# Weight splits moved from GpSimd to VectorE, first product's columns ahead of W2's, and layer 3's last normalisation moved one step on

## What was changed

GpSimd no longer makes low parts of weights; VectorE makes them, each part ahead of its columns. The first graph's first product is done per part as W1 is split, for two thirds of the columns, and the last third, which holds the attention columns, when those are there. Before the first step VectorE now works on W1 and one part of W2; the other parts of W2 come in step 0, W3's in steps 1 and 2. The loads are put in another order. In every step, layer 3's Newton steps for 1/sqrt, the last normalisation and the store move to the next step, the Newton steps ahead of the low part of x1 on VectorE and the normalisation between layer 3's score and its exponential on ScalarE. There is one step more. Parts of the diff that only delete the old places are cut.

```diff
-    STEPS = B + 4
+    STEPS = B + 5
...
@@ -295,31 +296,33 @@
                 back2(i - 2, r - 2)
                 load_adj(i + 2, r + 2)
                 load_xt(i + 2, r + 2)
+                store_res(i - 5, r - 5)
                 columns1(i, r)
                 back1(i, r)
                 load_x(i, r)
                 if is_step(i, 0):
-                    load_part(PARTS3[1])
+                    for u in PARTS3:
+                        load_part(u)
                 columns3(i - 3, r - 3)
                 back3(i - 3, r - 3)
-                store_res(i - 4, r - 4)
 
             load_xt(0, 0)
+            sp.dma_start(a1_rows[0][:, :], rows(a_src1.rearrange("h f -> (h f)"), HF)).then_inc(vectors1_in, 16)
             load_part(0)
-            sp.dma_start(a1_rows[0][:, :], rows(a_src1.rearrange("h f -> (h f)"), HF)).then_inc(vectors1_in, 16)
             sp.dma_start(a1_rows[1][:, :], rows(a_dst1.rearrange("h f -> (h f)"), HF)).then_inc(vectors1_in, 16)
             for u in PARTS1[1:]:
                 load_part(u)
+            sp.dma_start(b1_rows[:, 0:HF], rows(b1, HF)).then_inc(bias1_in, 16)
             sp.dma_start(a2_rows[:, 0, :], rows(a_src2.rearrange("h f -> (h f)"), D)).then_inc(vectors2_in, 16)
             sp.dma_start(a2_rows[:, 1, :], rows(a_dst2.rearrange("h f -> (h f)"), D)).then_inc(vectors2_in, 16)
-            sp.dma_start(b1_rows[:, 0:HF], rows(b1, HF)).then_inc(bias_in, 16)
-            sp.dma_start(b2_rows[:, :], rows(b2, D)).then_inc(bias_in, 16)
             load_adj(0, 0)
+            load_xt(1, 1)
             load_adj(1, 1)
-            load_xt(1, 1)
+            load_part(PARTS2[0])
+            sp.dma_start(b2_rows[:, :], rows(b2, D)).then_inc(bias2_in, 16)
             sp.dma_start(a3_rows[:, :, :].rearrange("p a b -> p (a b)"),
                          rows(a3.rearrange("f o -> (f o)"), 2 * D)).then_inc(vectors3_in, 16)
-            for u in (*PARTS2, PARTS3[0]):
+            for u in PARTS2[1:]:
                 load_part(u)
             run(sp, step)
             for c in range(2):
@@ -343,20 +346,33 @@
                 c = r % 2
                 if not live(g):
                     return
+
+                def columns(k, chunks):
+                    return split_matmul(
+                        [wide[:, ch, 0:C1P] for ch in chunks], k, KT1,
+                        (xt_hi[:, c, k * P:(k + 1) * P], xt_lo[:, c, k * P:(k + 1) * P]),
+                        (lambda n: w1_hi[:, k, chunks[n] * C1P:(chunks[n] + 1) * C1P],
+                         lambda n: w1_lo[:, k, chunks[n] * C1P:(chunks[n] + 1) * C1P]))
+
                 if kts[0] == 0:
-                    if isinstance(g, int) and g == 0:
-                        wait_weight(pe, PARTS1)
                     wait(pe, xt_hi_s, g)
                     wait(pe, xt_lo_s, g)
                     wait(pe, xl_s, g - 1)
                     wait(pe, wh_lo_s, g - 4)
                     wait(pe, p2_lo_s, g - 3)
-                for k in kts:
-                    mm = split_matmul(
-                        [wide[:, ch, 0:C1P] for ch in range(3)], k, KT1,
-                        (xt_hi[:, c, k * P:(k + 1) * P], xt_lo[:, c, k * P:(k + 1) * P]),
-                        (lambda ch: w1_hi[:, k, ch * C1P:(ch + 1) * C1P],
-                         lambda ch: w1_lo[:, k, ch * C1P:(ch + 1) * C1P]))
+                if is_step(g, 0):
+
+                    for k in kts:
+                        pe.wait_ge(w_hi_made, k + 1)
+                        pe.wait_ge(w_lo_made, k + 1)
+                        mm = columns(k, (0, 1))
+                    if kts[-1] == KT1 - 1:
+                        wait_weight(pe, PARTS1)
+                        for k in range(KT1):
+                            mm = columns(k, (2,))
+                else:
+                    for k in kts:
+                        mm = columns(k, (0, 1, 2))
                 if kts[-1] == KT1 - 1:
                     mm.then_inc(xw1_s, 1)
 
@@ -660,9 +676,14 @@
 
             def step(i, r):
                 x2_halves(i - 2)
+                if is_step(i, 1):
+                    attention_hi(PARTS2)
                 x1_halves(i - 3)
+                if is_step(i, 3):
+                    attention_hi(PARTS3)
                 xt_halves(i + 1, r + 1)
                 leaky3(i - 4)
+                normalise3(i - 5, r - 5)
                 exp3(i - 4)
                 p3_halves(i - 4)
                 p1_halves(i - 1)
@@ -671,19 +692,16 @@
                 leaky_out3(i - 4)
                 elu_exp(i - 1, 0)
                 elu_exp(i - 1, 1)
-                if is_step(i, 0):
-                    attention_hi(PARTS2)
                 xl_halves(i)
                 root_guess(i - 4, ln3, mv3_s, lnv3_s, guess3_s)
                 ht_halves(i - 1, 0)
                 p2_halves(i - 2)
                 ht_halves(i - 1, 1)
                 wh_halves(i - 3)
-                normalise3(i - 4, r - 4)
                 if is_step(i, 0):
-                    weight_hi(PARTS3[1:])
+                    weight_hi(PARTS2[3:])
                 if is_step(i, 1):
-                    attention_hi(PARTS3)
+                    weight_hi(PARTS3)
                 leaky1(i)
                 root_guess(i - 2, ln2, mv2_s, lnv2_s, guess2_s)
                 exp1(i, [0, 1])
@@ -692,13 +710,25 @@
 
             xt_halves(0, 0)
             weight_hi(PARTS1)
+            weight_hi(PARTS2[:1])
             attention_hi(PARTS1)
-            weight_hi(PARTS2)
-            weight_hi(PARTS3[:1])
+            weight_hi(PARTS2[1:3])
             run(act, step)
 
         @block.vector
         def _(dve):
+            def weight_lo(us):
+                for u in us:
+                    (_, cols, hi, lo, *_), kt, n, _src, raw, _before, _done = parts[u]
+                    dve.wait_ge(w_hi_made, u + 1)
+                    dve.tensor_tensor(lo[:, kt:kt + n, 0:cols], raw, hi[:, kt:kt + n, 0:cols],
+                                      ALU.subtract).then_inc(w_lo_made, 1)
+
+            def attention_lo(us):
+                number, cols, hi, lo, wa, _vectors = parts[us[0]][0]
+                dve.wait_ge(wa_hi_made, number)
+                dve.tensor_tensor(lo[:, :, cols:], wa[:, :, :], hi[:, :, cols:], ALU.subtract).then_inc(wa_lo_made, 1)
+
             def attention_columns(us, vectors_in):
                 dve.wait_ge(vectors_in, 16 if vectors_in is vectors3_in else 2 * 16)
                 for u in us:
...
@@ -851,7 +880,10 @@
                 att_h(i - 2, r - 2)
                 denominator(i - 1, den1, rden1, p1_s, H, p1_n_s, rden1_s)
                 x2_rest(i - 2)
+                newton(i - 5, ln3, guess3_s, step3_s, factor3_s, rstd3_s, nmr3_s, res_s)
                 x1_rest(i - 3)
+                if is_step(i, 3):
+                    attention_lo(PARTS3)
                 negative_max(i - 4, e3[:, :], nmax3[:, :], e3_s, nmax3_s, p3_s, 1)
                 denominator(i - 4, den3, rden3, p3_s, 1, p3_lo_s, rden3_s)
                 p3_rest(i - 4)
@@ -864,28 +896,41 @@
                 statistics(i - 4, ln3, y3, y3_s, bn3_s, mv3_s)
                 elu(i - 1, 1)
                 if is_step(i, 0):
-                    attention_columns(PARTS2[3:], vectors2_in)
-                if is_step(i, 0):
-                    attention_columns(PARTS3[:1], vectors3_in)
+                    weight_lo(PARTS2[1:3])
+                    attention_columns(PARTS2[1:3], vectors2_in)
                 if is_step(i, 1):
-                    attention_columns(PARTS3[1:], vectors3_in)
-                newton(i - 4, ln3, guess3_s, step3_s, factor3_s, rstd3_s, nmr3_s, res_s)
+                    attention_lo(PARTS2)
                 ht_rest(i - 1, 0)
                 p2_rest(i - 2)
                 att_wh(i - 3, r - 3)
                 ht_rest(i - 1, 1)
                 wh_rest(i - 3)
+                if is_step(i, 1):
+                    weight_lo(PARTS3[:1])
+                    attention_columns(PARTS3[:1], vectors3_in)
+                if is_step(i, 2):
+                    weight_lo(PARTS3[1:])
+                    attention_columns(PARTS3[1:], vectors3_in)
+                    dve.wait_ge(product_made, products_through(PARTS3[-1]))
                 residual2(i - 2, r - 2)
                 statistics(i - 2, ln2, y2, y2_s, bn2_s, mv2_s)
                 negative_max(i, e1[:, :, :], nmax1[:, :], e1_s, nmax1_s, p1_s, H)
                 newton(i - 2, ln2, guess2_s, step2_s, factor2_s, rstd2_s, nmr2_s, x1_s)
+                if is_step(i, 0):
+                    weight_lo(PARTS2[3:])
+                    attention_columns(PARTS2[3:], vectors2_in)
 
             dve.memset(b1_rows[:, HF:C1], 0.0).then_inc(pads_made, 1)
             dve.memset(wa2[:, :, 2:4], 0.0).then_inc(pads_made, 1)
             dve.memset(wa3[:, :, 2:4], 0.0).then_inc(pads_made, 1)
-            attention_columns(PARTS1, vectors1_in)
-            attention_columns(PARTS2[:3], vectors2_in)
-            dve.wait_ge(bias_in, 2 * 16)
+            weight_lo(PARTS1[:1])
```

(23 more changed lines are left out.)

## The program it belongs to

```python
def gat_layer(x, mask, W, a_src, a_dst, bias):          # 4 heads of 256, then 1 of 512
    xl = (x @ W).reshape(B, N, H, F)
    e = leaky(einsum(xl, a_src)[:, :, None, :] + einsum(xl, a_dst)[:, None, :, :])
    attn = softmax(where(mask[..., None], e, NEG_INF), axis=1)
    return einsum('bsdh,bshf->bdhf', attn, xl) + bias   # heads side by side, or their mean

h = elu(gat_layer(x, mask, W1, a_src1, a_dst1, b1))
x1 = layernorm(x + gat_layer(h, mask, W2, a_src2, a_dst2, b2))
Wh = x1 @ W3
e = leaky((Wh @ a[:512])[:, :, None] + (Wh @ a[512:])[:, None, :])
attention = softmax(where(adj > 0, e, -9e15), axis=1)
out = layernorm(x1 + leaky(einsum('bij,bjf->bif', attention, Wh)))
```

## Where the time went without the edit

| what | before |
|---|---|
| measured time, median of 3 (lowest to highest) | 2611.45 us (2611.25 to 2612.71) |
| profiled execution: time, span | 2608.03 us, 2606.2 us |
| TensorE (PE) busy | 2488.2 us, 95% |
| VectorE (DVE) busy | 1850.8 us, 71% |
| ScalarE (ACT) busy | 1874.7 us, 72% |
| GpSimd (POOL) busy | 1352.7 us, 52% |
| PE busy in 0:20, 20:40, 40:60, 60:80, 80:100 us | 0.00, 8.55, 5.88, 12.33, 17.31 us |
| PE busy in 200 us from 400 and from 600 us | 197.54, 197.44 us |
| PE busy in 2540:2560, 2560:2580, 2580:2607 us | 16.68, 9.93, 7.56 us |

### One profiled run, no edit

One profiled execution on the slowest core, in us unless ns is written; L12 is line 12 of the kernel. 1 busy time (PEld: TensorE's weight loads), 2 busy tenths in 40 slices (PEclk: granted clock), 3 DMA queues, 4 the chain that ended last, 5 costly groups with the idle time before them and its releaser, 6 DMA issues.

```text
span 2606.2 us, 58767 instructions
## 1 busy us (share of the span) xinstructions
PE 2488.2 (95%) x18304; PEld 2417.4 (93%) x18304; DVE 1850.8 (71%) x4724; ACT 1874.7 (72%) x4750; POOL 1352.7 (52%) x1302
## 2 busy tenths in 40 slices
PE   2899999999999999999999999999999999999995
PEld 2899999999999999999999999999999999999994
DVE  7577777777777777777776776777777776776774
ACT  2577777777777777777777777777777777777774
POOL 6455555555555555555555555555555555555551
PEclk8999999999999999999999999999999999999997
DMA  4122122222222122221222122221222122122110
GB/s 153 45 68 64 63 71 62 63 71 61 63 71 62 63 71 62 63 72 61 63 71 63 62 72 61 63 71 62 63 69 64 63 72 61 63 71 62 63 62 22
DMA packets 138693, 171.73 MB, mean 66 GB/s; under 512 B 20752, under 2 KB 69904, under 8 KB 138384
## 3 DMA queue, kind: packets, MB, share of 16 engines
q1 hardware_dynamic: 138384, 167.97, 20.7%
HBM read 133.96 MB, written 33.95 MB: 64 GB/s over the span
## 4 chain that ended last, share of the span: by engine, by line
issue 35%; PE 33%; POOL 22%; ACT 5%; DVE 4%; DMA 1%; POOLq 0%; SPq 0%; DVEq 0%; ACTq 0%
PE wide L336 14%; PE pair L336 11%; POOL xl_lo L982 7%; POOL p_n L921 3%; POOL x_b L934 3%; POOL y L967 2%; POOL mask L955 2%; PE heads L389 2%; ACT lr L637 2%; POOL z L928 2%; POOL z L948 1%; POOL mask L959 1%; DVE ht_lo L765 1%; PE score L432 1%; PE pair L432 1%
## 5 line engine op out<-in xcount | busy, mean ns | idle before, releaser
L336 PE MATMUL pair<-w_hi,ht_hi 128*128 128x258 f32 x2048 | 422.6, 288 | 35.3 <-DVE ht_lo L765 35.3
L336 PE MATMUL pair<-w_lo,ht_hi 128*128 128x258 f32 x2048 | 414.9, 284 | 0.0
L336 PE MATMUL pair<-w_hi,ht_lo 128*128 128x258 f32 x2048 | 414.4, 283 | 0.0
L336 PEld LDWEIGHTS pair<-w_hi,ht_hi 128*128 128x128 f32 x2048 | 325.2, 189 | 73.5 <-issue 62.1
L982 POOL TENSOR_TENSOR xl_lo<-xl,xl_hi 128x1024 fp32r<-128x1024 f32 x128 | 304.8, 2381 | 159.1 <-ACT xl_hi L532 159.1
L336 PE MATMUL wide<-w_hi,xt_hi 128*128 128x344 f32 x1536 | 348.1, 335 | 40.0 <-POOL w_lo L915 28.7
L336 PE MATMUL wide<-w_lo,xt_hi 128*128 128x344 f32 x1536 | 327.7, 322 | 0.0
L336 PE MATMUL wide<-w_hi,xt_lo 128*128 128x344 f32 x1536 | 325.4, 320 | 0.0
L336 PEld LDWEIGHTS pair<-w_hi,ht_lo 128*128 128x128 f32 x2048 | 320.0, 191 | 0.0
L336 PEld LDWEIGHTS pair<-w_lo,ht_hi 128*128 128x128 f32 x2048 | 317.8, 190 | 0.0
L967 POOL TENSOR_TENSOR y<-lr,x 128x512 f32<-128x512 f32 x128 | 164.7, 1287 | 253.5 <-ACT lr L637 253.5
(11 more groups left out here) (113 smaller groups left out, 6402.6 us busy)
## 6 DMA issues: line engine op xcount, KB each, us to landing
xt<-in_x_t SPq DMA_DIRECT2D x128, 256.0 KB, 3.2
rows<-att_d SPq DMA_DIRECT2D x128, 256.0 KB, 3.4
x_in<-in_x SPq DMA_DIRECT2D x128, 256.0 KB, 3.6
out<-res SPq DMA_DIRECT2D x128, 256.0 KB, 3.1
rows<-att_d SPq DMA_DIRECT2D x256, 64.0 KB, 3.1
adj<-in_adj_t SPq DMA_DIRECT2D x128, 64.0 KB, 3.1
att_d<-att1t SPq DMA_DIRECT2D x512, 0.5 KB
w_raw<-in_w SPq DMA_DIRECT2D x9, 512.0 KB, 3.7
```

What stands on the lines that cost most here:

```text
L336: mm = pe.matmul(d, lhs[a], rhs[b](ch), start=(k == 0 and n == 0), stop=(k == kts - 1 and n == 2), skip_group_check=True)
```

## Expected

The prediction took TensorE to set the full steps, so the gain lay in filling the pipeline: 18 us earlier at W2's first product, less 3 given back, makes 15 us. It forecast 2596 us, range 2587 to 2605.

## Timing with the edit

Change in run time: -0.71%.

The changed kernel took 2593.52 us (median of 4 runs, 2592.18 to 2594.58) against 2611.77 us for the kernel before (4 runs, 2611.25 to 2612.71): 18.25 us less, a ratio of 0.9929 with a 95% interval of 0.9912 to 0.9947.

A forecast was written before the change was run, and what follows sets the result against it.

The forecast's parts named there:

- full steps gain nothing: In the 120-odd full steps: about nothing gained; TensorE sets the pace and its 0.23 us wait before W2's product stays.
- the attention columns of W1 are done near 25 us: Filling, first product: W1's columns done near 25 us, last third near 29, add near 30 instead of 44.91, 15 us earlier.
- the reciprocal of graph 0's softmax sums comes near 45 us: Filling, graph 0's softmax: the reciprocal comes near 45 instead of 59.04 us, 14 us earlier.
- W2's product starts 18 us earlier: Filling, W2's first product: 18 us earlier than 73.88, as 4.6 us of W3's columns ahead of ht_lo go too.
- 3 us are given back: Step 2: W3's second part lies ahead of the residual and the next maximum, which costs 3 us.
- layer 3's move costs nothing in the expected case: Layer 3's moved Newton steps and last normalisation: no term in the sum of 18 - 3, only a warning.
- the warning: Full steps, layer 3's softmax: p_lo slipping 0.2 us in each of 125 steps loses 25 us, giving 2621 us; slower 0.07.

## Afterwards

### Why the prediction was right

**The main cause.** The kernel is 18.25 us faster because weight work that was done ahead of the first graphs no longer delays them while the pipeline fills. In the traces VectorE's add on graph 0's first product came at 30.07 instead of 44.91 us and graph 0's product with W2 at 56.12 instead of 73.88. A full step is as long as before (19.54 us, the mean of 124), and its one steady wait of TensorE is 0.23 us in both traces, so what is gained at the start is kept over 120 steps: the changed kernel leads by 17.30 us at the add of graph 3 and by 16.86 at that of graph 127.

Two things delayed graph 0 before, and they worked together: more parts stood ahead of it, and VectorE's products of weights with attention vectors (the column products) ran beside GpSimd's splits. Three of W1's took 2.55 to 2.60 us there where 0.41 is the time alone, and four of W2's 2.81 to 2.87 where it is 0.68, about 15 us of VectorE's time ahead of that add. With three parts of W2 put back ahead of the first step, and the splits left on VectorE, the add came at 37.43 us; with the splits put back on GpSimd, in the new order, at 33.89; with both as before at 44.91. No run has the old order with only the splits moved.

**What each part is worth**, by putting it back into the changed kernel alone: W3's split and columns in steps 0 and 1, near their old places, 7.6 us more; three parts of W2 ahead of the first step, 4.4; the splits on GpSimd, 4.3; the first product in one piece, 3.6; layer 3's last normalisation in its old step, 3.5 us less. The sum is 7.6 + 4.4 + 4.3 + 3.6 - 3.5 = 16.4 us, near the 18.25; from the ratios to the kernel before the parts are 8.6, 5.0, 5.2, 4.2 and -2.4, and the sum is 20.6. So no one part carries the gain, and how far the parts overlap is open. The new order of the loads was not put back by itself: VectorE's first column product began at 9.14 us, behind a split of 1.23, instead of 10.05, and how much of the gain that made is not shown.

**The steps of the prediction.**

- That full steps gain nothing, because TensorE sets their length and its one wait, for the low part of layer 1's output (ht_lo, the input of W2's product), stays: right. TensorE waited 29.1 us in all for ht_lo in the full steps before, 28.6 after.
- That the attention columns of W1 are done near 25 us, the last third of the first product near 29 and the add near 30: right. They were done at 24.1, 28.5 and 30.07. VectorE's split of a part was put at 1.2 us, from an add of the same width, and took 1.22.
- That the reciprocal of graph 0's softmax sums comes near 45 us: 46.05, 13 us earlier and not 14. Some column products still ran against GpSimd's other work; the longest took 2.88 us where 0.68 is the time alone.
- That W2's product starts 18 us earlier: 17.76, since W3's columns, 4.6 us of VectorE's time, no longer stand ahead of ht_lo. With W3's work put back near its old places, TensorE's wait for ht_lo went from 0.87 to 6.89 us.
- That 3 us are given back because W3's second part now stands ahead of layer 2's residual: right in size, but in this pair by luck. The lead at the start of graph 2's first product was 81.95 - 61.98 = 19.97 us, and at the add of graph 3 it was 17.30. (It had grown from 17.76 because graph 0's product with W2 took 8.07 us before, with a granted clock of 0.50 from 74 to 78 us, and 5.86 after, at 1.00.) The 2.67 us went where the clock fell in the changed kernel: graph 1's product with W2, with layer 2's attention product in it, took 9.25 us at a granted clock of 0.50 from 74 to 78 us, against 6.55 us (93.58 to 100.13) at 1.00 before.

```profile
73.47 0.77 PE L339 MATMUL pair<-w_hi,ht_hi 128*128 128x258 f32 x2 [0.91 <-DVE ht_lo L795]
...
82.72 0.64 PE L339 MATMUL wide<-w_hi,xt_hi 128*128 128x344 f32 x3
```

  TensorE shows no wait for W3 there, as it came later. In the trace with only layer 3's normalisation put back into its old step, TensorE stayed at full clock (1.00 from 70 to 90 us) and the wait is plain:

```profile
78.05 0.76 DVE L741 CUSTOM_DVE_ANT_0 lr<-w_raw,x 128x512 f32<-128x512 f32 x1
...
78.86 0.75 DVE L824 SCALAR_TENSOR_TENSOR y<-score,rden,x_b 128x512 f32<-128x512 f32 x1
...
82.21 0.81 ACT L666 ACTIVATE x<-y,ln 128x512 f32<-128x512 f32 x1 [0.16 <-DVE ln L848]
...
83.08 0.66 PE L467 MATMUL score<-ident,x 128*128 128x128 f32 x4 [1.61 <-ACT x L666]
```

  The residual y follows W3's last column on VectorE, the normalisation follows y, and TensorE waits 1.61 us for it. From the start of graph 2's first product to the add of graph 3 this kernel took 27.40 us and the kernel before 25.23. So the step is worth about 2.2 us at full clock.
- That layer 3's move costs nothing in the expected case: wrong, though not where the warning stood. The prediction feared for the full steps, where the Newton steps for 1/sqrt (four small operations of VectorE, 0.93 us) stand ahead of layer 3's softmax: 25 us lost if that slipped by 0.2 us a step. That did not come. Its sum has no term for the emptying, where nothing hides those steps: with layer 3's normalisation back in its old step the kernel took 2590.05 us, 3.5 less than the changed one, and TensorE's wait for the low part of layer 3's softmax (p_lo) fell from 4.46 to 3.53 us in one of the last steps.

So the time was forecast at 2596, which is a gain of 15 us, and measured at 2593.52, a gain of 18.25. The traces bear out the mechanism: a lead of 16.86 us at the last graph, and 3.4 us less of it at the end. That makes the 13.4 us between the spans of the two profiled executions. That the time came within 2.5 us of the forecast is in part luck, as two things that the sum left out pull against each other: the 3.4 us lost in the emptying, and the 4.85 us by which the medians differ more than the profiled pair. Part of the latter goes with TensorE's mean granted clock, 0.989 in the profiled execution before and 0.987 in the one after; executions of the two kernels at the same mean clock differ by 15.3 to 17.9 us.

**Why the full steps did not suffer.** Two waits that were there before took up the 0.93 us of the Newton steps. The first: VectorE waited for ScalarE's high part of x1 (x_hi) before it made the low part (x_lo), 69.8 us in 122 waits from 100 to 2500 us. In the changed kernel the Newton steps stand in that place, and one wait of 0.7 us is left. One step before, then one after:

```profile
141.65 0.69 DVE L826 TENSOR_TENSOR x_lo<-score,x_hi 128x512 fp32r<-128x512 f32 x1 [0.58 <-ACT x_hi L605]
```

```profile
2411.53 0.68 DVE L855 TENSOR_TENSOR x_lo<-score,x_hi 128x512 fp32r<-128x512 f32 x1
```

So p_lo starts 0.24 us later against TensorE's transposes of x1 (3.56 us after their start before, 3.80 now, medians). The second: p_lo has its inputs in SBUF and overlaps with a GpSimd addition in 123 of its 128 instances, all but those in the emptying. All 128 of them, before and after (duration in ns, least, median and greatest):

```profile
L847 DVE SCALAR_TENSOR_TENSOR p_lo<-p,rden,p_hi x128: 350/948/958, 124.4 to 2596.2; 128x128 fp32r<-128x128 f32 x128
```

```profile
L876 DVE SCALAR_TENSOR_TENSOR p_lo<-p,rden,p_hi x128: 352/706/954, 107.1 to 2582.8; 128x128 fp32r<-128x128 f32 x128
```

It ended 0.14 to 0.16 us after GpSimd's addition in all 123 before the change, and in 121 of 123 after it. It starts later now, has less of that addition ahead of it, and its median is 0.24 us shorter, so it ends as long before TensorE's product of it as before (medians 0.63 and 0.62 us). That is read from the traces; no run took GpSimd's addition away. In the emptying that addition is gone, p_lo takes 0.35 to 0.54 us, and there the delay shows.

The Trainium skill ("SBUF — State Buffer", sections "SBUF: two separate sides" and "Who interferes with whom") says that VectorE's operations with two inputs in SBUF and GpSimd's that read SBUF share a port pair, which the one that starts first holds for its whole instruction while the other blocks. The traces here agree: a column product of VectorE took 0.68 us alone and 2.85 during a split on GpSimd.

### What to carry to other kernels

In a pipeline whose full steps are bound by one engine, time saved before the first full step is kept to the end (17.30 us at graph 3, 16.86 at graph 127), so put one-time work such as splitting weights no earlier than its first use needs it, and never ahead of a chain that starts the next stage. Work with two inputs in SBUF on VectorE and GpSimd at the same time is not two engines' worth of work: 0.68 us became 2.85 here. Moving small steps into the next iteration has to be read in the emptying too: what full steps hide is paid there, here with 3.4 us.

### What the runs showed of the hardware

TensorE's clock differed between executions at the same place. In the changed kernel it waited 1.62 us before the transposes at 71.31 us and 0.91 us before W2's product at 73.47, and from then to about 79 us it ran at a granted clock of 0.50, the lower of its two levels. Its windows (length, busy us and instructions of PE, PEld, DVE, ACT, POOL, granted clock, DMA share, GB/s):

```profile
74.00:76.00 2.00, 2.00 (x12) 2.00 (x11) 2.00 (x5) 0.00 (x0) 0.37 (x1) 0.50 0.82 222
76.00:78.00 2.00, 2.00 (x8) 1.71 (x8) 2.00 (x5) 0.28 (x1) 1.73 (x2) 0.50 0.07 24
```

With layer 3's normalisation put back into its old step it waited 1.61 and 0.91 us at the same two places, and the granted clock from 70 to 90 us was 1.00:

```profile
70.00:80.00 10.00, 7.91 (x61) 7.50 (x62) 9.15 (x18) 4.34 (x10) 5.43 (x4) 1.00 0.16 54
80.00:90.00 10.00, 8.25 (x57) 7.75 (x55) 6.70 (x18) 6.39 (x20) 3.96 (x4) 1.00 0.14 40
```

The lower clock cost little here: from W2's product of graph 0 to the add of graph 3 it was 33.76 us against 33.26 in these two kernels, as TensorE waited 1.61 us for VectorE's work on W3 in the second case. What makes the difference between the two executions is open.
